# A planned pass of at most 128 slots put last in each expert layer, and returned from one tile of slots in two column halves

**Profiler page.** One profiled execution on the slowest core, in us unless ns is written; L12 is line 12 of the kernel. 1 busy time (PEld: TensorE's weight loads), 2 busy tenths in 40 slices (PEclk: granted clock), 3 DMA queues, 4 the chain that ended last, 5 costly groups with the idle time before them and its releaser, 6 DMA issues.

```text
span 658.5 us, 19983 instructions
## 1 busy us (share of the span) xinstructions
PE 603.8 (92%) x7713; PEld 468.6 (71%) x7713; DVE 512.6 (78%) x1183; ACT 337.2 (51%) x628; POOL 113.8 (17%) x207
## 2 busy tenths in 40 slices
PE   6999999989779998989998699999988999999975
PEld 3646999975469988989986344444445898899973
DVE  6698999966789999999983585455566988969863
ACT  3542000013257887988873452223033988879871
POOL 2000000000152034323141100000003032325330
PEclk8999999998999998999999799999998999999998
DMA  8903000000669999999814930000023796969834
GB/s 292 340 1 130 3 2 3 2 4 1 223 256 334 325 326 308 325 336 328 302 20 112 379 137 0 1 0 1 1 96 143 238 345 191 367 171 378 246 106 144
DMA packets 34473, 113.90 MB, mean 173 GB/s; under 512 B 5032, under 2 KB 5624, under 8 KB 34240
## 3 DMA queue, kind: packets, MB, share of 16 engines
q1 hardware_dynamic: 29616, 107.20, 45.0%
q0 software_dynamic: 2400, 4.05, 4.2%
q10 hardware_dynamic: 2352, 1.23, 0.8%
HBM read 104.22 MB, written 8.24 MB: 171 GB/s over the span
## 4 chain that ended last, share of the span: by engine, by line
PE 64%; DVE 16%; issue 8%; ACT 6%; DMA 3%; POOL 1%; POOLq 0%; SPq 0%; ACTq 0%; DVEq 0%
PE pb L1857 11%; PE pb L1858 11%; PE pb L1859 11%; PE pb L1987 9%; DVE r_split L1180 8%; PE pb L2125 4%; ACT r_split L873 3%; PE pb L1877 3%; PE pb L1980 2%; PE pb L1981 2%; PE pb L2158 2%; PE pb L2160 2%; PE pb L2159 2%; DMA x_dram<-r_work,rows_i 1%; DVE r_work L1666 1%
## 5 line engine op out<-in xcount | busy, mean ns | idle before, releaser
L1857 PE MATMUL pb<-r_work,r_split 128*128 128x144 f16 (+9 forms) x800 | 143.7, 223 | 14.1 <-DVE r_work L1679 4.7
L1180 DVE SCALAR_TENSOR_TENSOR r_split<-r_stage,r_split 128x1024 f16<-128x1024 f32 (+1 forms) x104 | 142.5, 1384 | 15.9 <-ACT r_split L873 15.2
L1859 PE MATMUL pb<-r_work,r_split 128*128 128x144 f16 (+9 forms) x800 | 143.8, 224 | 0.0
L1858 PE MATMUL pb<-r_work,r_split 128*128 128x144 f16 (+9 forms) x800 | 143.8, 224 | 0.0
L873 ACT ACTIVATE r_split<-r_stage 128x1024 f16<-128x1024 f32 (+1 forms) x104 | 121.8, 1188 | 13.9 <-PE pb L2160 12.2
L2158 PE MATMUL pb<-r_work,r_split 128*128 128x64 f16 (+9 forms) x544 | 98.8, 223 | 5.1 <-DVE r_work L1666 2.4
L2159 PE MATMUL pb<-r_work,r_split 128*128 128x64 f16 (+9 forms) x544 | 98.8, 223 | 0.0
L2160 PE MATMUL pb<-r_work,r_split 128*128 128x64 f16 (+9 forms) x544 | 98.8, 223 | 0.0
L1857 PEld LDWEIGHTS pb<-r_work,r_split 128*128 128x128 f16 x800 | 78.1, 99 | 19.3 <-issue 8.7
L1987 PE MATMUL pb<-r_work 128*128 128x256 f16 x512 | 84.5, 274 | 1.0 <-issue 1.0
L1980 PE MATMUL pb<-r_work 128*128 128x64 f16 x512 | 83.9, 193 | 0.1
(11 more groups left out here) (303 smaller groups left out, 1244.7 us busy)
## 6 DMA issues: line engine op xcount, KB each, us to landing
r_stage<-in_chunks SPq DMA_DIRECT2D x72, 512.0 KB, 5.6
r_stage<-in_chunks SPq DMA_DIRECT2D x32, 768.0 KB, 5.8
r_gnn<-in_chunks SPq DMA_DIRECT2D x32, 768.0 KB, 7.1
r_gnn<-in_cheb_lin SPq DMA_DIRECT2D x3, 1024.0 KB, 9.0
x_dram<-x_sb SPq DMA_DIRECT2D x12, 256.0 KB, 6.4
r_split<-in_cheb_lin SPq DMA_DIRECT2D x3, 1024.0 KB, 16.2
x_sb<-x_dram SPq DMA_DIRECT2D x8, 256.0 KB, 4.2
x_sb<-in_x SPq DMA_DIRECT2D x4, 256.0 KB, 3.6
```

The source lines that it names most:

```text
L1180: V.scalar_tensor_tensor(x.lo(g), x.stage(g), W_SCALE, x.hi(g), ALU.mult, ALU.subtract)\
L1857: MM(o, sh, mh, start=start, stop=False)
L1858: MM(o, sh, ml, start=False, stop=False)
L1859: return MM(o, sl, mh, start=False, stop=stop)
```

**Old kernel.**

| | us |
|---|---|
| median of three runs (659.85 to 661.51) | 661.36 |
| span of the profiled execution | 658.5 |
| TensorE busy in it | 603.8 (92%) |
| VectorE busy | 512.6 (78%) |
| ScalarE busy | 337.2 (51%) |
| GpSimd busy | 113.8 (17%) |

**Computes.**

```python
# layer 0
gate, up = jnp.split(x @ Wgu + bgu, 2, axis=-1)
act = (up + 1.0) * quick_gelu(gate)
acc = acc + (act @ Wd + bd) * w_e[:, None]      # over 8 experts, w_e is 0 where not chosen
...
# layer 1
h = jax.nn.gelu(jnp.einsum('nd,edh->enh', xf, W1) + b1[:, None, :], approximate=False)
o = jnp.einsum('enh,ehd->end', h, W2) + b2[:, None, :]
y = jnp.einsum('ne,end->nd', comb, o)
```

**Modification.** In each plan the last two passes change places: in layer 0 the last is now the one of 120 slots and in layer 1 the one of 96, and the pass of 160 comes ahead of it and goes through DRAM in two tiles. A last pass of one tile is transposed into two banks of PSUM, 256 columns in each, and is returned in two column halves rather than in two tiles of slots.

```diff
-    PLAN = (((0, 0, 144), (2, 0, 152), (7, 0, 80), (3, 0, 144), (6, 0, 104), (4, 0, 136), (5, 0, 120), (1, 0, 160)),
-            ((0, 0, 64), (1, 0, 248), (6, 0, 64), (2, 0, 248), (7, 0, 64), (3, 0, 248), (1, 248, 64), (5, 0, 96),
-             (4, 0, 160)))
+    PLAN = (((0, 0, 144), (2, 0, 152), (7, 0, 80), (3, 0, 144), (6, 0, 104), (4, 0, 136), (1, 0, 160), (5, 0, 120)),
+            ((0, 0, 64), (1, 0, 248), (6, 0, 64), (2, 0, 248), (7, 0, 64), (3, 0, 248), (1, 248, 64), (4, 0, 160),
+             (5, 0, 96)))
...
+            def tiles_sent(self, e):
+
+                return self.tiles(None) if self.final(e) else self.tiles(e)
...
+        def back_parts(x, e):
+
+
+            if len(x.tiles(e)) == 2:
+                return [(s, n, 0, D, 4 + s) for s, n in x.tiles(e)]
+            return [(0, x.width(e), 0, HALF, 4), (0, x.width(e), HALF, D, 5)]
...
-                for s, n in x.tiles(e):
+                for s, n in x.tiles_sent(e):
                     pool.indirect_dma_start(x_dram[f], bass.IndirectOffsetOnAxis(ap=rows_i[0:n, e, s:s + 1], axis=0),
...
                 def finish(last):
-                    act_hi(x, last * J + (J - 1), J - 1, False, S)
+                    act_hi(x, last * J + (J - 1), J - 1, False, x.width(last))
...
-                    for s, m in enumerate((P, TAIL)):
-                        nc.scalar.activation(back_hi[0:m, s, :], pb[4 + s][0:m, :], ACT.Identity,
+                    for s, m, a, b, y in back_parts(x, last):
+                        nc.scalar.activation(back_hi[0:m, s, a:b], pb[y][0:m, a:b], ACT.Identity,
                                              scale=back_share[0:m, s:s + 1]).then_inc(back_hi_ready, 1)
...
             def slots_of(x, e):
 
 
+                if x.final(e):
+                    ch.link(V.memset(slots[:, e, :, :], 0.0))
...
                 for s, n in x.tiles(p):
                     for d in range(K):
-                        last = nc.tensor.transpose(pb[4 + s][0:n, d * P:(d + 1) * P], x.yT[:, d, P * s:P * s + n],
-                                                   ident[:, :])
-                last.then_inc(x.y_psum, 1)
+                        bank = 4 + d // 2 if last and len(x.tiles(p)) == 1 else 4 + s
+                        mm = nc.tensor.transpose(pb[bank][0:n, d * P:(d + 1) * P], x.yT[:, d, P * s:P * s + n],
+                                                 ident[:, :])
+                mm.then_inc(x.y_psum, 1)
...
+                    for i, (s, m, a, b, _) in enumerate(back_parts(x, last)):
+                        pe.wait_ge(back_hi_ready, 2 * f + i + 1)
+                        for t in range(T):
+                            MM(pb[t][:, a:b], back_hot[s][0:m, t * P:(t + 1) * P], back_hi[0:m, s, a:b], start=i == 0,
+                               stop=False, skip_group_check=True)
+                    pe.wait_ge(back_lo_ready, 2 * f + 2)
+                    for t in range(T):
+                        for i, (s, m, a, b, _) in enumerate(back_parts(x, last)):
+                            mm = MM(pb[t][:, a:b], back_hot[s][0:m, t * P:(t + 1) * P], back_lo[0:m, s, a:b], start=False,
+                                    stop=i == 1, skip_group_check=True)
+                        mm.then_inc(back_psum, 1)
```

More of the change, by code:

```diff
@@ L165, in build_network @@
         back_hot = [view(r_mid, s, N, F16) for s in range(2)]
+        HALF = 256
         back_hi = view(r_mid, 2, 2 * D, F16, "p (s d) -> p s d", s=2)
@@ L449, in __init__ @@
                 self.splits = [range(done[i], done[i + 1]) for i in range(self.chunks)]
-                assert done[-1] == self.chunks and self.plan[-1][2] == S
+                assert done[-1] == self.chunks and self.plan[-1][2] <= P
                 for i in range(self.chunks):
@@ L469, in tiles @@
                 return ((0, n),) if n <= P else ((0, P), (1, n - P))
+            def tiles_sent(self, e):
+                return self.tiles(None) if self.final(e) else self.tiles(e)
             def sent(self, e):
-                return 16 * sum(len(self.tiles(p)) for p in range(e + 1))
+                return 16 * sum(len(self.tiles_sent(p)) for p in range(e + 1))
             def tails(self, e):
-                return sum(len(self.tiles(p)) - 1 for p in range(e + 1))
+                return sum(len(self.tiles_sent(p)) - 1 for p in range(e + 1))
             def extra(self, e):
@@ L1718, in finish @@
                                     1.0, None, ALU.subtract).then_inc(back_tab, 1)
-                    act_lo(x, last * J + (J - 1), J - 1, S)
+                    act_lo(x, last * J + (J - 1), J - 1, x.width(last))
                     dve.wait_ge(back_tab, 2 * f + 2)
-                    for s in range(2):
-                        V.tensor_scalar(back_hot[s], iota_n[:, :], back_node[:, s:s + 1], None, ALU.is_equal)\
+                    for s, m, a, b, _ in back_parts(x, last):
+                        V.tensor_scalar(back_hot[s][:, a:b], iota_n[:, a:b], back_node[:, s:s + 1], None, ALU.is_equal)\
                             .then_inc(back_hot_ready, 1)
@@ L1725, in finish @@
                     dve.wait_ge(x.y_psum, last + 1)
[L1726 to L1729, removed]
+                    for i, (s, m, a, b, y) in enumerate(back_parts(x, last)):
+                        dve.wait_ge(back_hi_ready, 2 * f + i + 1)
+                        V.scalar_tensor_tensor(back_lo[0:m, s, a:b], pb[y][0:m, a:b], back_share[0:m, s:s + 1],
+                                               back_hi[0:m, s, a:b], ALU.mult, ALU.subtract).then_inc(back_lo_ready, 1)
                 with dve.If(n < 1):
@@ L2170, in turn_out, with turn_last @@
                 turn_last(x, p)
-            def turn_last(x, p):
+            def turn_last(x, p, last=False):
                 pe.wait_ge(x.yt_act, 2 * p + 2)
@@ L2221, in finish @@
                         pe.wait_ge(x.xghi, last * x.hi_parts + 2 * x.hi_parts)
-                    turn_last(x, last)
+                    turn_last(x, last, True)
                     pe.wait_ge(back_hot_ready, 2 * f + 2)
[L2224 to L2237, removed]
+                    for i, (s, m, a, b, _) in enumerate(back_parts(x, last)):
[9 more added lines that the diff above has]
+                        mm.then_inc(back_psum, 1)
                 with pe.If(n < 1):
```

**Predicted.** The prediction took the load of x, not TensorE, to set the end of the second layer, and gave the load more slack in the first. Gains of 0.8 and 1.7 us gave 661.36 - 2.5 = 658.9 us, range 655.5 to 662.0.

**Effect.** The kernel needs nearly the same time, 0.41% less.

The changed kernel takes 656.92 us (median of 18 runs) against 660.16 us of the kernel before (18 runs). The ratio is 0.9959 with a 95% interval of 0.9943 to 0.9975, so the change is worth about 2.7 us, between 1.7 and 3.8 (the two medians alone lie 3.2 us apart).

What follows compares the result with a forecast made beforehand.

Steps and rivals of the forecast that it cites:

- The total: Both expert layers together: 1.7 us gained in the first and 0.8 us in the second, 2.5 us in all.
- the products and the return behind the last weight splitting get 4 to 5 us shorter: End of second layer: narrower matmuls free some 2.3 us, fewer transposes and a halved return the rest; similar for the first.
- the wider pass ahead costs about what it hides of a wait for sending: Pass of 160 ahead of the last: no net cost; in the slower case 1.5 us in each layer with nothing hidden.
- a second transfer costs 1.9 us: Sending the pass of 160 to DRAM as two tiles: the second indirect transfer adds 0.30 + 1.57 = 1.9 us.
- the narrower last pass reaches its sending step 1.2 us earlier: Last pass, ahead of the load of x: sending step reached about 1.2 us earlier, an estimate offsetting the second transfer.
- the load of x sets the end of the second layer: Second layer's final additions: x lands near 650.8 us, so the load, not TensorE, limits the gain to 0.8 us of 5.
- the load sets the end of the first layer too, with more slack: First layer's final additions: the load had more slack than in the second layer, so 1.7 us gained there.

**Why the prediction was right, and where a step was not.**

The main cause of the measured gain is the new plan in the first layer, where the return (the matmuls that bring the last pass back to its rows) ends earlier. With the new plan in the first layer alone the kernel was 2.4 us faster (interval 1.0 to 3.8), with it in the second layer alone 1.0 us (2.2 to none), and with both 2.7 us (1.7 to 3.8). Both plans reach the fourth send of the first layer (the indirect transfer that adds its fourth pass to x in DRAM) alike, 59.6 to 60.3 us after the first send. Counted from there TensorE's last return product ends 3.3 us sooner, after 66.7 us instead of 70.0, in every trace. Most of that is lost again before the next layer: its transposes of x start after 83.2 to 83.7 us instead of 83.5 to 84.9. So the traces show that the return ends earlier and what takes most of it back; how 2.4 us are left in the time they do not show in full.

- The total. 2.5 us were forecast and 2.7 measured, split as 1.7 and 0.8 us, which the runs of one layer alone allow. The time itself came out 2 us under the forecast, 656.92 instead of 658.9, also because 18 runs put the kernel before at 660.16 us where three had put it at 661.36.
- That the products and the return behind the last weight splitting get 4 to 5 us shorter. Right, and a little small: from the last send to the end of the return it is 8.1 us instead of 13.7 in the first layer and 5.8 instead of 12.1 in the second.
- That the wider pass ahead costs about what it hides of a wait for sending. Wrong in the first layer, where the term was put at nothing: the new plan needs 0.8 us more from the fourth send to the fifth, 1.0 more to the sixth and 0.45 more to the last, the same in every trace. These 2.2 us leave 3.3 of the 5.6.
- That a second transfer costs 1.9 us. Right in kind and a little too large: 1.64 and 1.66 us for the 32 rows of the second tile.
- That the narrower last pass reaches its sending step 1.2 us earlier. Not seen. In the second layer the last send starts 12.00 to 12.02 us after the one ahead of it on the new plan and 11.67 to 11.78 on the old, and from the fourth send 56.77 to 57.53 us on the new plan and 55.45 to 57.67 on the old. The steps up to there still split weights on ScalarE, 1.05 us for each chunk at either width, and a narrower pass does not shorten that; this reason is argued from the rows, not tried.
- That the load of x sets the end of the second layer. Right. The first and the last addition into x are released by it, TensorE was done 3.5 us before the first addition in the trace of the changed kernel, and with the second tile not sent the piece from the last send to the end fell to 15.49 us from 16.24 to 17.57. Over the whole layer, from the fourth send to the end, the traces show no gain: 72.71 to 74.54 us on the old plan, 73.30 to 75.10 on the new.
- That the load sets the end of the first layer too, with more slack. Wrong. With the second tile not sent the load was issued about a microsecond earlier and nothing was gained. TensorE, done with the return, leaves a branch, stands still, and then runs 30 filler matmuls ahead of the transposes; from the end of that gap to the transposes it is 9.6 to 9.9 us in all eight traces, of either plan. The gap, which the forecast did not have at all, grew from 3.8 to 5.0 us to 6.9 to 7.4 and took back most of what the return had freed. That the 1.7 us fit the measurement is luck: two costs that the forecast left out, the wider pass and the gap, stood in for a load that does not set this end.
- Why that gap grew. It ends 2.4 to 3.0 us after one packet of instructions in all eight traces, and on the new plan that packet is recorded 4.05 to 4.95 us after the return's end instead of 1.30 to 2.55. The return's earlier end lets ScalarE start two bias broadcasts of 256 KB at the moment when TensorE leaves the branch and x is loaded. With the two issued long before, the packet was there after 0.80 us, the gap was 3.43 us, the load landed in 4.2 us instead of 7.9, and the transposes came 3.3 us sooner. That shows the collision in one trace against four; the whole kernel was not measurably faster for it (0.9954 against 0.9959), so how much it costs in the whole stays open. VectorE does not set the transposes: with a reduction of 4.41 us ahead of its leaving the branch, its additions began 0.86 us after the reduction, and neither the gap nor the transposes moved.

From the norm ahead of the first expert layer, where no changed instruction has run, to the end the trace of the kernel before takes 487.61 us and that of the changed kernel 486.70; with the new plan in the first layer alone it was 483.92. The traces of the first pair thus account for 0.9 of the 2.7 us. The rest may be scatter, as two executions were 2.6 us apart before any changed instruction had run, or may come with rebuilding the program: the kernel before with only the two broadcasts moved was 2.0 us faster (0.6 to 3.5) with no stretch of its trace shorter. No run tells these apart.

**What to carry to other kernels.**

Work that is cut at the end of a stage pays only down to the next thing that ends there, so list them all with their ends: here the load, the engine's restart behind a branch, and the filler matmuls behind it. An engine that gets free earlier also starts its next transfers earlier; look at what these will meet. Compare traces from a mark that both share, as a difference of whole spans can be older than the change, and see that no changed work runs ahead of the mark: 0.8 us of cost lay ahead of the fifth send.

**What the runs showed of the hardware.**

- Behind a branch TensorE stood still for 3.4 to 7.4 us in eight traces. In each of them one packet of kind "instruction" (0.02 MB) was recorded 0.8 to 4.95 us into that gap, and TensorE started 2.43 to 2.98 us after it. On the new plan the long gaps went with two broadcasts of 256 KB at the same time.
- Four loads of 256 KB landed in a median of 3.6 to 4.2 us in four traces where no broadcast was issued at the same time, and in 6.7 to 7.9 us in three where two broadcasts of 256 KB from another queue were; in one where these came 1.2 us later it was 5.1 us.
- A second indirect transfer of 32 rows held GpSimd 1.34 to 1.38 us, nearly as long as the 1.63 to 1.64 us of the 128 rows ahead of it.
